# A banded attention's second pass over 192 instead of 256 columns a head

## What was changed

The values lie by whole token tiles, not shifted by 64. A query tile's own 128 keys make one block; the 64 keys after it, which only its second half of queries can reach, and the 64 keys before it, which only its first half can reach, share one block of 64 columns: the former on partitions 0 to 63, the latter on 64 to 127. For these, two more copies of the values are kept, each zero in one half of the partitions, filled by GpSimd once a sequence. The exp runs on 768 columns.

```diff
+        mask_c = sb("mask_c", [P, 3 * BAND], BF16)
-        vaug = sb("vaug", [P, TILES + 1, HEADS, DH + 1])
+        vaug = sb("vaug", [P, TILES, HEADS, DH + 1])
+        vhalf = [sb(f"vhalf{k}", [P, TILES, HEADS, DH + 1]) for k in range(2)]
...
+        def probs_of(i):
+            return pt[i % 2][:, :, :, :].rearrange("p h j q -> p (h j q)")[:, 0:3 * HPS * BAND].rearrange("p (h k) -> p h k", h=HPS)
...
+            c(pool.memset(mask_c[:, 0:P], 0.0))
+            c(pool.affine_select(out=mask_c[:, 0:P], ..., base=BAND, pattern=[[1, P]], channel_multiplier=-1))
+            c(pool.affine_select(out=mask_c[:, 0:P], ..., base=BAND, pattern=[[-1, P]], channel_multiplier=1))
+            c(pool.tensor_copy(mask_c[0:BAND, P:P + BAND], mask_k[0:BAND, P:P + BAND]))
+            c(pool.tensor_copy(mask_c[BAND:P, P:P + BAND], mask_k[BAND:P, BAND:P]))
...
+            for k in range(2):
+                c(pool.memset(vhalf[k][BAND * (1 - k):P - BAND * k, :, :, :], 0.0))
...
             def C(b0, b1):                               # GpSimd
+                if b0 is not None:
+                    pool.wait_ge(S["v_r"], b0 * 2 + 2)
+                    settle(pool)
+                    for k in range(2):
+                        r = slice(BAND * k, BAND * (k + 1))
+                        pool.tensor_copy(vhalf[k][r, :, :, :], vaug[r, :, :, :]).then_inc(S["vh_r"], 1)
+                    pool.wait_ge(S["vh_r"], b0 * 2 + 2)
...
-                    act.activation(pt[par][:, :, :, :], bank(2 * par, 2), ACT.Exp, scale=float(DH) ** -0.5).then_inc(S["p_r"], 1)
+                    act.activation(probs_of(par), bank(2 * par, 2).rearrange("p (h k) -> p h k", h=HPS)[:, :, 0:3 * BAND], ACT.Exp, scale=float(DH) ** -0.5).then_inc(S["p_r"], 1)
...
                     def scores_k(i):                     # TensorE
                         pe.wait_ge(S["p_r"], nth("p_r", base + i - 2))
-                        for h in range(HPS):
-                            o = bank(2 * (i % 2) + h // 2)[:, (h % 2) * 256:(h % 2) * 256 + 256]
-                            q = qs[s % 2][0:K_ALL, h, i * P:(i + 1) * P]
-                            pe.matmul(o, identb[:, :], mask_k[:, :], start=True, stop=False)
-                            for j in range(2):
-                                t = pe.matmul(o[:, j * P:(j + 1) * P], ks[s % 2][0:K_ALL, h, (i + j) * P:(i + j + 1) * P], q, start=False, stop=(j == 1))
+                        q, k = qs[s % 2], ks[s % 2]
+                        for n in range(2):
+                            o = bank(2 * (i % 2) + n).rearrange("p (h k) -> p h k", h=2)
+                            pe.matmul(o[:, :, 0:3 * BAND], identb[:, :], mask_c[:, :].unsqueeze(1).broadcast_to([P, 2, 3 * BAND]), start=True,
+                                      stop=False, skip_group_check=True)
+                            for h in range(2):
+                                pe.matmul(o[:, h, 0:P], k[0:K_ALL, 2 * n + h, i * P + BAND:i * P + BAND + P], q[0:K_ALL, 2 * n + h, i * P:(i + 1) * P],
+                                          start=False, stop=True, skip_group_check=True)
+                            for h in range(2):
+                                for r, kc, qc in ((0, P + BAND, BAND), (BAND, 0, 0)):
+                                    t = pe.matmul(o[r:r + BAND, h, P:P + BAND], k[0:K_ALL, 2 * n + h, i * P + kc:i * P + kc + BAND],
+                                                  q[0:K_ALL, 2 * n + h, i * P + qc:i * P + qc + BAND], start=False, stop=True, skip_group_check=True)
                         t.then_inc(S["s2_p"], 1)
...
                     def values(i):
...
-                        for j in range(2):
-                            for h in range(HPS):
-                                t = pe.matmul(o[32 * h:32 * h + DH + 1, (i % 4) * P:(i % 4 + 1) * P], vaug[:, i + j, s * HPS + h, :],
-                                              pt[i % 2][:, h, j, :], start=False, stop=(j == 1), skip_group_check=True)
+                        c0 = (i % 4) * P
+                        for h in range(HPS):
+                            t = pe.matmul(o[32 * h:32 * h + DH + 1, c0:c0 + P], vaug[:, i, s * HPS + h, :], probs_of(i)[:, h, 0:P],
+                                          start=False, stop=True, skip_group_check=True)
+                        for k, to, qc in ((0, i + 1, BAND), (1, i - 1, 0)):
+                            for h in range(HPS if 0 <= to < TILES else 0):
+                                t = pe.matmul(o[32 * h:32 * h + DH + 1, c0 + qc:c0 + qc + BAND], vhalf[k][:, to, s * HPS + h, :],
+                                              probs_of(i)[:, h, P:P + BAND], start=False, stop=True, skip_group_check=True)
                         t.then_inc(S["pv_p"], 1)
```

More of the change, by code:

```diff
@@ L474, in _ @@
                                  pattern=[[1, P]], channel_multiplier=-1))
+            c(pool.memset(mask_c[:, 0:P], 0.0))
+            c(pool.affine_select(out=mask_c[:, 0:P], in_=mask_c[:, 0:P], compare_op=ALU.is_ge, fill=NEG, base=BAND,
+                                 pattern=[[1, P]], channel_multiplier=-1))
+            c(pool.affine_select(out=mask_c[:, 0:P], in_=mask_c[:, 0:P], compare_op=ALU.is_ge, fill=NEG, base=BAND,
+                                 pattern=[[-1, P]], channel_multiplier=1))
+            c(pool.tensor_copy(mask_c[0:BAND, P:P + BAND], mask_k[0:BAND, P:P + BAND]))
+            c(pool.tensor_copy(mask_c[BAND:P, P:P + BAND], mask_k[BAND:P, BAND:P]))
             c(pool.memset(zerob[:, :], 0.0))
@@ L1025, in C @@
                     t.then_inc(S["rt_p"], 1)
-                    pe.matmul(bank(3)[:, 0:P], xnT[:, N:N + P], wqkv_s[:, 2 * P:3 * P], start=True, stop=True).then_inc(S["v_p"], 1)
                     to_heads(0)
                     for j in range(TILES):
-                        t = pe.matmul(bank(4 + j // 4)[:, (j % 4) * P:(j % 4 + 1) * P], xnT[:, j * P:(j + 1) * P], wqkv_s[:, 2 * P:3 * P],
+                        t = pe.matmul(bank(4 + j // 4)[:, (j % 4) * P:(j % 4 + 1) * P], xnT[:, BAND + j * P:BAND + (j + 1) * P], wqkv_s[:, 2 * P:3 * P],
                                       start=True, stop=True)
@@ L1037, in C @@
                         pe.wait_ge(S["rt_r"], b0 + 1)
-                        pe.wait_ge(S["v_r"], b0 * 3 + 1)
                 if b1 is not None:
@@ L1056, in C @@
                     if b0 is not None:
-                        pe.wait_ge(S["v_r"], b0 * 3 + 3)
+                        pe.wait_ge(S["v_r"], b0 * 2 + 2)
                     dt(0)
@@ L1149, in scores_q @@
                             pe.matmul(o[r:r + BAND, :], qs[s % 2][0:K_QK, h, i * P + r:i * P + r + BAND],
-                                      ks[s % 2][0:K_QK, h, i * P + r:i * P + r + 3 * BAND], start=True, stop=False, skip_group_check=True)
+                                      ks[s % 2][0:K_QK, h, i * P + r:i * P + r + 3 * BAND], start=(h % 2 == 0), stop=False,
+                                      skip_group_check=True)
                     for k in range(2):
@@ L1419, in C @@
                     dve.tensor_tensor(pr[:, :, :, :], pr[:, :, :, :], mx[:, :, :].unsqueeze(3).broadcast_to(sh), ALU.subtract).then_inc(S["rexp_i"], 1)
[L1420 to L1423, removed]
+                    dve.wait_ge(S["v_p"], b0 + 1)
                     for k in range(2):
@@ L1484, in C @@
                     dve.wait_ge(S["x0_in"], b0 + 1)
-                    dve.wait_ge(S["v_r"], b0 * 3 + 3)
+                    dve.wait_ge(S["v_r"], b0 * 2 + 2)
                     assert n0[0] == N_LINK0, n0
@@ L1794 @@
 STAGES = 6
-N_CST = 28
+N_CST = 35
 RING = 4
@@ L1816 @@
     "att_r", "wo_p", "stz", "wg_in", "x0_in", "dl_r", "du_r", "carry_r", "yg_r", "nm_hi", "nm_rest", "nm_mid", "x0_r",
-    "fin_r", "ld_p", "ud_r", "du0_r",
+    "fin_r", "ld_p", "vh_r", "ud_r", "du0_r",
 )
@@ L1827 @@
     from concourse.bass_utils import run_bass_kernel_spmd
-    nc = bacc.Bacc("TRN2", target_bir_lowering=False, num_devices=1)
+    nc = bacc.Bacc("TRN2", target_bir_lowering=False, num_devices=1, dynamic_dma_scratch_size=4096)
     arrays, args = {}, []
```

## The program it belongs to

```python
x = x + attn0(xn) + moe(xn)          # layer 0, xn = layernorm(x)
x = x + mamba(xn) + fp4_ffn(xn)      # layer 1, xn = layernorm(x)

def attn0(xn):                       # H = 16 heads, DH = 8, HALF = 64
    q, k, v = split(xn @ Wqkv + bqkv)              # each 4 x 16 x 1024 x 8
    scores = einsum('bhid,bhjd->bhij', q, k) * DH ** -0.5
    scores = where(abs(i - j) <= HALF, scores, finfo.min)
    out = einsum('bhij,bhjd->bhid', softmax(scores), v)
    return out @ Wout + bout
```

## Where the time went without the edit

| what | value |
|---|---|
| median of 3 runs | 1555.77 us (1551.03 to 1564.45) |
| profiled execution, its own time | 1557.69 us |
| its span | 1555.9 us |
| mean granted TensorE clock, share of full speed | 0.942 |
| TensorE matmul busy | 1310.2 us (84%) |
| VectorE busy | 1147.2 us (74%) |
| ScalarE busy | 756.7 us (49%) |
| GpSimd busy | 683.6 us (44%) |
| mask matmuls of the second pass, L1257 | 123.4 us, 512 of them |
| score matmuls of the second pass, L1259 | 123.1 us, 1024 of them |
| value matmuls, L1273 | 79.9 us, 2048 passes |
| exp of the second pass, L824 | 129.9 us, 128 of them |

### Its profile

One profiled execution on the slowest core, in us unless ns is written; L12 is line 12 of the kernel. 1 busy time (PEld: TensorE's weight loads), 2 busy tenths in 40 slices (PEclk: granted clock), 3 DMA queues, 4 the chain that ended last, 5 costly groups with the idle time before them and its releaser, 6 DMA issues.

```text
span 1555.9 us, 26753 instructions
## 1 busy us (share of the span) xinstructions
PE 1310.2 (84%) x9046; PEld 784.2 (50%) x9046; DVE 1147.2 (74%) x1981; ACT 756.7 (49%) x1160; POOL 683.6 (44%) x554
## 2 busy tenths in 40 slices
PE   4799988996999889988998888978998889855556
PEld 3466654743555566634554566624555566422224
DVE  5344456467999787767997888766997887489885
ACT  3322142457676254566774345465773435254321
POOL 4000000007898154227896254146895254066453
PEclk8799997998999999998999999998999999989987
DMA  6210012014110021023110031133110030022110
GB/s 182 63 39 1 1 29 52 3 46 119 48 48 21 29 52 44 15 85 95 49 47 15 26 62 32 35 88 77 48 49 14 8 87 4 14 83 72 32 33 13
DMA packets 54753, 72.28 MB, mean 46 GB/s; under 512 B 8292, under 2 KB 25596, under 8 KB 54564
## 3 DMA queue, kind: packets, MB, share of 16 engines
q1 hardware_dynamic: 49456, 68.40, 17.1%
q10 hardware_dynamic: 5156, 2.12, 0.5%
HBM read 61.36 MB, written 9.04 MB: 45 GB/s over the span
## 4 chain that ended last, share of the span: by engine, by line
PE 62%; DVE 16%; issue 9%; ACT 4%; POOL 3%; DMA 3%; SPq 1%; DVEq 0%; POOLq 0%; ACTq 0%; PEldq 0%
PE ps L965 16%; PE ps L1106 10%; PE ps L979 4%; PE ps L1257 3%; PE ps L1273 3%; PE ps L1259 3%; DVE xn L1540 3%; PE ps L1149 2%; PE ps L1153 2%; PE ps L1091 2%; PE ps L1320 2%; PE ps L987 2%; DVE x L1525 2%; DVE negmax L1597 2%; DVE hc L1551 2%
## 5 line engine op out<-in xcount | busy, mean ns | idle before, releaser
L965 PE MATMUL ps<-xnT,w1T 128*128 128x512 f32 (+1 forms) x768 | 382.0, 620 | 23.9 <-ACT sa L694 12.0
L521 POOL TENSOR_TENSOR dBu<-du,bs 128x512 f32<-128x512 f32 x208 | 269.0, 1295 | 57.6 <-DMA bs<-b_d 25.9
L1106 PEld LDWEIGHTS ps<-w2T,hT 128*128 128x128 f32 (+1 forms) x1536 | 193.9, 196 | 92.7 <-issue 63.8
L1106 PE MATMUL ps<-w2T,hT 128*128 128x128 f32 (+1 forms) x1536 | 199.3, 281 | 23.5 <-DVE x L1525 22.5
L965 PEld LDWEIGHTS ps<-xnT,w1T 128*128 128x128 f32 (+1 forms) x768 | 132.7, 189 | 153.6 <-issue 110.6
L1514 DVE TENSOR_TENSOR hT<-sa,ps 128x512 f32<-128x512 f32 (+1 forms) x192 | 130.6, 680 | 102.2 <-PE ps L965 80.6
L779 ACT ACTIVATE ps<-delta,A_s 128x512 f32<-128x512 f32 x208 | 142.1, 689 | 107.3 <-DVE x_in L1540 62.3
L694 ACT ACTIVATE sa<-ps 128x512 f32<-128x512 f32 (+1 forms) x192 | 110.3, 594 | 164.2 <-PE ps L965 163.4
L824 ACT ACTIVATE pt<-ps 128x1024 f32<-128x1024 f32 x128 | 129.9, 1021 | 89.5 <-PE ps L1259 89.5
L1597 DVE TENSOR_REDUCE negmax<-ps 128x4 f32<-128x768 f32 x128 | 120.4, 957 | 40.9 <-PE ps L1153 40.1
L529 POOL COPY x<-x 128x1024 f32<-128x1024 f32 x4 | 4.1, 1037 | 312.2 <-DVEq L192 292.0
(11 more groups left out here) (262 smaller groups left out, 2362.4 us busy)
## 6 DMA issues: line engine op xcount, KB each, us to landing
bs<-b_d SPq DMA_DIRECT2D x104, 256.0 KB, 3.3
qs<-parts_d SPq DMA_DIRECT2D x144, 64.0 KB
ks<-parts_d SPq DMA_DIRECT2D x144, 64.0 KB
parts_d<-part SPq DMA_DIRECT2D x8, 768.0 KB, 3.6
att<-b_d SPq DMA_DIRECT2D x12, 256.0 KB, 3.8
hb<-b_d SPq DMA_DIRECT2D x12, 256.0 KB, 3.6
x_in<-in_L_attn_x SPq DMA_DIRECT2D x4, 512.0 KB, 4.6
st<-in_L_ffn_w SPq DMA_DIRECT2D x16, 128.0 KB, 5.7
```

The costliest lines, as they stand in the source:

```text
L521: pool.tensor_tensor(dBu[g][n_ % 2][:, :] if t < EARLY else late_product(b0, n_, g), du[:, g, tb * HALF:(tb + 1) * HALF], bs[n_ % RING][:, ...
L965: pe.matmul(bank((2, 6)[k % 2] if gate else k % 2)[0:m, :], w1T[:, k // 3, gate * F + f0:gate * F + f0 + m], xnT[:, BAND + tb * HALF:BAND ...
L1106: t = pe.matmul(out_bank(tb, e)[:, s * P:(s + 1) * P], hT[e % 2][0:m, c, s * P:(s + 1) * P], w2T[0:m, e, c, :], start=(c == 0), stop=(c == 2))
```

## Expected

TensorE was taken to bound the second pass's steady part, VectorE close behind. Scores (-0.1 us) and values (+0.1 us) left its step about even; with exp about -2 us and setup about +3 us, the forecast was 1557 us, range 1537 to 1580.

## Timing with the edit

The edit cost 3.7% of the run time.

The changed kernel took 1628.31 us (median of 4 runs, 1602.77 to 1645.2), the kernel before 1553.4 us beside it: a ratio of 1.0371, 95% interval 1.0226 to 1.0516. It is slower, where no change was forecast. Its four runs line up by TensorE's mean granted clock: 1602.77 us at 0.910, 1623.63 at 0.891, 1632.99 at 0.885, 1645.2 at 0.877. The profile is of the last of these; the ratio leaves the two slowest out.

What follows compares the result with a forecast made beforehand.

Steps and rivals of the forecast that it cites:

- All terms were priced at the full clock: Second attention pass: TensorE's step of 1.56 us, scores 1.00 and values 0.56, was the base, with no term for the clock.
- Scores save 0.1 us a step: Second-pass scores: masks and full products save about 0.55 us of 0.90, four pairs of small products add 0.23.
- Values cost 0.1 us more, at worst 0.28: Second-pass values: 16 passes become 24, same columns; 0.56 us by columns, 0.84 by passes, a third of that taken.
- The strongest way to the other side: Values limited by instructions, not columns: +0.28 - 0.1 us a step over some 120 steps, 1580 us; slower by over 1%: 0.28.
- The exp gets 0.2 us shorter, worth 2 us: Second-pass exp loses a quarter of its elements, some 0.2 us, counting only at the ends of passes: about -2 us.
- Setup costs 3 us: GpSimd's setup on the chain from the start: two memsets and five small operations add about 3 us.
- VectorE is close behind, so savings pass on only partly and losses nearly whole: Second attention pass: VectorE busy 15.83 us of 18 against TensorE's 15.94, so TensorE savings pass on partly, losses nearly whole.

## Looking back

### Why the prediction was wrong

The forecast was no change, 1557 us with a range of 1537 to 1580; the kernel took 1628.31 us, 1.0371 times the kernel before (interval 1.0226 to 1.0516). The main cause is TensorE's clock. The new second pass makes eight products of 64 by 64 a step, and with them the granted clock fell from 1.00 (2.4 GHz) to 0.50 (1.2 GHz) in about half of the steps, where a step takes 2.76 us for 1.69. With those eight products replaced by four of 128 by 64 (the outer keys' scores are then those of other keys), and all else of the change in place, the kernel took 1548.5 us, and the masks of 384 columns averaged 342 ns for 425.

- **All terms were priced at the full clock.** This is the step that failed most: the sum had no term for the clock. In the profiled execution, the slowest of the four, 53% of the steps ran at half clock (137 of 256 masks took 500 ns or more, for 330 to 340), which is 68 steps x 1.07 us = 73 us; the longer step adds 128 x 0.13 = 17 us. Together 90 us, by this estimate, against 86.2 us by which the four attention stages grew. That the clock is a cause and not a companion is shown by adding work: with 128 unused columns more in each mask, the mean clocks of the four runs were 0.917 to 0.940, where they had been 0.877 to 0.910, and the median fell from 1628.31 to 1592.05 us. With each mask made twice the clock was 0.938 (0.942 before the change) and the time 1612.51 us: most of what the clock gave back, the added columns cost. Taking work away did the opposite: without the 16 outer value passes the kernel rose to 1660.9 us at 0.839. The Trainium skill (TensorE: Matmul & The Clock Gate, section What's actually happening) says that the throttled state is the default and activity releases it. The traces agree in so far as added columns brought the full clock back. They also show the clock at 0.50 through 38 us in which the matmul records leave no gap (4.00 us busy of 4.00).
- **Scores save 0.1 us a step.** Wrong in sign: they went from 1.00 to 1.13 us. Fewer columns of masks and full products did save what was forecast: without the small products the scores take 0.67 us. The term mis-sized is the small products: a pair was put at 0.06 us, from products of 64 by 192 that follow each other in the first pass, so 0.23 us a step for four pairs. They cost 0.46, for the switches to and from them were put at nothing. In the timeline of the changed kernel the second pair starts 0.05 us after the first, as forecast. But the first pair starts 0.20 us after the first of two whole-array products, which take 0.11 us where another whole-array load follows, and the next mask starts 0.13 us after the second pair. The Trainium skill (TensorEngine Tiling (Array Packing), section Key Properties) says that changing the tiling mode drains TensorE; the 0.09 us of waiting at the first switch agrees.
- **Values cost 0.1 us more, at worst 0.28.** They cost nothing: 24 passes took 0.56 us as 16 had, with the same columns in all. The kernel before with only its values split in this way took 1558.75 us (ratio 0.9993, interval 0.9953 to 1.0032). The strongest way to the other side that the prediction named, slower by the number of passes to 1580 us, is therefore not how it became slower.
- **The exp gets 0.2 us shorter, worth 2 us.** The size was right, 1021 to 809 ns; the 2 us cannot be seen, as ScalarE then only waited longer for TensorE, 195.8 us for 89.5.
- **Setup costs 3 us.** The setup's next memset starts 4.8 us later; 2.0 us of it are left at the end of the first expert stage.
- **VectorE is close behind, so savings pass on only partly and losses nearly whole.** Right in both. Whole-array products made the step 0.23 us shorter than before, 29 us over 128 steps, and the attention stages only 5 us shorter. The traces show where the saving went: in each of the last three attention stages TensorE then waits once for 3.4 to 4.0 us (0.8 to 1.2 before) on an exp that stands behind a scan activation waiting for VectorE, and in that wait the clock falls to half for 3 to 7 us. The change's losses passed on nearly whole, 86 of the estimated 90 us.

Two things stay open. What of the small products lowers the clock was not separated: that each loads weights of 76 rows by 64 columns where the large ones load 76 by 128, or that TensorE waits at the switches around them. And why the clock came back at one moment and not at another within the same work (at 257 and at 322 us in the profile) no run explains; the changed kernel's runs, 1602.77 to 1645.2 us, are the longer the lower their mean clock.

### What to carry to other kernels

Where a change puts small matmuls between whole-array ones, price it at both clocks before trusting a sum of columns, and read the granted clock of that very stretch first when the result is slow: here fewer columns came out 75 us slower. Ask of small products next to large ones what the switch costs, since a pair priced among its own kind was 0.06 us and among whole-array ones 0.12. If the same columns can be had from the whole array, even with half of the output unused, that form is the one to try first; here such a form lost nothing, but it gained nothing that can be measured over the kernel before (ratio 0.9962, interval 0.9922 to 1.0003).

### What was not expected of the hardware

Adding useless matmul columns sped the kernel up (128 more in each mask: 1628.31 to 1592.05 us, at mean clocks of 0.917 to 0.940 for 0.877 to 0.910), and taking value passes away slowed it down (to 1660.9 us). TensorE stayed at 1.2 GHz through 38 us in which its matmul records left no gap. And 24 value passes of 128 and 64 columns, each into nine columns of the array, took the same 0.56 us as 16 of 128.
